# Normalization and splitting between two graph layers, done chunk by chunk over four engines

**Trace summary.** How to read it: one execution, slowest core, us unless ns; L and a number is a source line. 1 busy time by engine, 2 the same in 40 slices (tenths; PEclk the granted TensorE clock), 3 DMA queues, 4 the chain that set the end, 5 groups by cost and what they waited for, 6 DMA issues and landing times. The chain is left out here.

```text
span 5902.8 us, 131170 instructions
## 1 busy us (share of the span) xinstructions
PE 4160.3 (70%) x29794; PEld 3329.6 (56%) x29794; DVE 4722.2 (80%) x10718; ACT 2486.0 (42%) x7406; POOL 4038.2 (68%) x4166
## 2 busy tenths in 40 slices
PE   3233344443444333499999999999999999999997
PEld 2122222222222222387777778777778778778776
DVE  3255566655555557699999999999999999999995
ACT  0000011100000000266666666666666666666663
POOL 4777777777777760477777777777777777777771
PEclk9966666666666666799999999999999999999997
DMA  4222222222222220888888888888888888888882
GB/s 101 45 59 59 64 63 64 58 59 58 59 58 59 56 52 12 188 172 175 173 173 174 174 176 173 174 175 173 173 175 176 173 176 174 173 174 176 175 175 63
DMA packets 629209, 739.44 MB, mean 125 GB/s; under 512 B 383640, under 2 KB 526744, under 8 KB 626808
## 3 DMA queue, kind: packets, MB, share of 16 engines
q0 software_dynamic: 166400, 384.48, 36.9%
q1 hardware_dynamic: 462376, 351.18, 21.2%
HBM read 313.88 MB, written 94.20 MB: 69 GB/s over the span
## 5 line engine op out<-in xcount | busy, mean ns | idle before, releaser
L976 POOL DMA_INDIRECT source<-table,idx_b x1664 | 1722.7, 1035 | 705.9 <-issue 487.3
L458 POOL DMA_INDIRECT rows<-table,idx_c x1664 | 1610.5, 968 | 574.5 <-issue 506.8
L1085 PE MATMUL p_sumb<-prodb,ident 128*128 128x192 f32 x6656 | 1234.7, 328 | 1.1 <-DVE prodb L1288 1.1
L1070 PE MATMUL p_w<-prod,ident 128*128 128x192 f32 x6656 | 1208.8, 330 | 20.4 <-DMA prod<-prod 19.1
L528 PE MATMUL win<-hot,rows 128*35 128x128 f32 x3328 | 651.5, 375 | 755.5 <-DVE hot L764 735.5
L1070 PEld LDWEIGHTS p_w<-prod,ident 128*128 128x128 f32 x6656 | 1096.5, 190 | 120.9 <-DMA prod<-prod 56.0
L1085 PEld LDWEIGHTS p_sumb<-prodb,ident 128*128 128x128 f32 x6656 | 1099.7, 189 | 65.7 <-DVE prodb L1288 1.7
L528 PEld LDWEIGHTS win<-hot,rows 128*35 128x35 f32 x3328 | 500.3, 158 | 975.7 <-issue 615.1
L1048 PE MATMUL p_w<-w_part,hid 96*128 96x512 bf16 (+1 forms) x3328 | 913.5, 356 | 181.8 <-DVE prod L1309 91.5
L776 DVE TENSOR_TENSOR acc<-acc,win 35x128 f32 x1664 | 465.0, 279 | 468.2 <-issue 257.6
L1303 DVE TENSOR_TENSOR prod<-p_w,v 128x768 f32<-128x768 f32 x832 | 789.7, 949 | 6.0 <-PE p_w L1070 6.0
(11 more groups left out here) (172 smaller groups left out, 4058.2 us busy)
## 6 DMA issues: line engine op xcount, KB each, us to landing
prod<-prod POOLq DMA_DIRECT2D x416, 768.0 KB
dst_row<-local_d SPq DMA_DIRECT2D x208, 512.0 KB
hid<-hid_d SPq DMA_DIRECT2D x208, 384.0 KB
hid_d<-high SPq DMA_DIRECT2D x312, 128.0 KB
nodes<-parts_d SPq DMA_DIRECT2D x1664, 24.0 KB
rows<-table,idx_c POOLq DMA_INDIRECT x1664, 2.5
hid_d<-middle SPq DMA_DIRECT2D x208, 128.0 KB
source<-table,idx_b POOLq DMA_INDIRECT x1664
```

Source lines behind the costliest of these rows:

```text
L458: pool.indirect_dma_start(rows[:, s, t], None, table, bass.IndirectOffsetOnAxis(ap=idx_c[:, s, t:t + 1], axis=0)).then_inc(rows_landed[s][ ...
L976: pool.indirect_dma_start(source[:, b, t], None, table1, bass.IndirectOffsetOnAxis(ap=idx_b[:, b, t:t + 1], axis=0)).then_inc(source_lande ...
L1070: mm = pe.matmul(p_suma[:, h * HT * OA:(h + 1) * HT * OA], ident[:], prod[:, h, u], start=(u == 0), stop=(u == 7))
L1085: mm = pe.matmul(p_sumb[:, h * HT * OB:(h + 1) * HT * OB], ident[:], prodb[:, h, :, u, 0:OB], start=(u == 0), stop=(u == 7))
```

**Timings so far.**

- median of 3 runs: 5900.29 us (5899.5 to 5902.77)
- profiled execution: 5904.57 us, span 5902.8 us
- busy share of the span: PE 70%, DVE 80%, ACT 42%, POOL 68%
- the stage between the layers: 2317.8 to 2390.1 us
- to the first store, 2317.8 to 2359.7: DVE busy 34.28, PE 10.64, ACT 1.57, POOL 0.00 us; DMA share 0.11
- splitting, 2359.7 to 2372.3: DVE busy 12.33 us, others 0; DMA share 0.89
- stores alone, 2372.3 to 2390.1: no engine busy; DMA share 1.22

**Reference program.**

```python
def _layernorm(x, axis=-1, eps=1e-05):
    m = jnp.mean(x, axis=axis, keepdims=True)
    v = jnp.var(x, axis=axis, keepdims=True)
    return (x - m) / jnp.sqrt(v + eps)

# _L0_gnn_ref: h = x @ W; attention weights ex over the edges into a node
    out = jax.ops.segment_sum(alpha[:, None] * h[src], dst, num_segments=N)
    return out + bias

x = _layernorm(x + _L0_gnn_ref(x, edge_index, W, att_src, att_dst, bias), axis=-1)
x = _layernorm(x + _L1_gnn_ref(x, src, dst, ...), axis=-1)   # gathers rows of x for both ends of each edge
```

**Patch.** The stage works on seven chunks of fourteen tiles (448 elements on each partition) in a software pipeline. VectorE keeps the division by the denominator (read straight from PSUM), the two reductions, the reciprocals and the two subtractions of the splitting. GpSimd adds bias and x, subtracts the mean and multiplies by the inverse deviation. ScalarE squares, takes the root and makes the three bf16 casts. SyncE issues the three stores of each chunk as that chunk is made, 22 transfers in place of 4. The copy `sums` is gone, and `acc` is declared on 128 partitions and used on 35 as before.

```diff
@@ acc @@
-        acc = layer0.enter_context(nc.sbuf_tensor("acc", [R0, ACC], F32))
+        acc = layer0.enter_context(nc.sbuf_tensor("acc", [P, ACC], F32))
...
-            sums = sb("sums", [P, NN, R0])
             sq = sb("sq", [P, NN, F])
             x1 = sb("x1", [P, NN, F])
-            stat = sb("stat", [P, 4, NN])
+            stat = sb("stat", [P, 6, NN])
             parts3 = sb("parts3", [P, NN, 3 * F], BF16)
             no_part = sb("no_part", [P, 3 * F], BF16)
             p_n = [ps("p_n0"), ps("p_n1")]
-            x_landed, sums_mm, sums_copied, d4, want_sqrt, got_sqrt, x1_made, x1_stored = (
...
+            def chunk(tile, c):
+                return tile[:, c * NG:(c + 1) * NG]
+            def part(c, n):
+                return parts3[:, c * NG:(c + 1) * NG, n * F:(n + 1) * F]
+            def per_node(row, c):
+                return stat[:, row, c * NG:(c + 1) * NG]
+            def spread(row, c):
+                return per_node(row, c).unsqueeze(2).to_broadcast([P, NG, F])
+            def sums(c):
+                return p_n[c % 2][:, 0:NG * R0].rearrange("p (n f) -> p n f", f=R0)
             block = st.enter_context(nc.Block())
             @block.sync
             def _(sp):
                 sp.dma_start(xn[:].rearrange("p n f -> p (n f)"), xN).then_inc(x_landed, 16)
-                sp.wait_ge(x1_made, 1)
-                sp.dma_start(table1.rearrange("(n p) f -> p n f", p=P), x1[:]).then_inc(x1_stored, 16)
-                sp.dma_start(rows_d, x1[:].rearrange("p n f -> p (n f)")).then_inc(x1_stored, 16)
-                sp.wait_ge(x1_made, 2)
-                sp.dma_start(parts_d[0:NN * P].rearrange("(n p) f -> p n f", p=P), parts3[:]).then_inc(x1_stored, 16)
+                sp.wait_ge(none_made, 1)
                 sp.dma_start(parts_d[NN * P:(NN + 1) * P], no_part[:]).then_inc(x1_stored, 16)
-                sp.wait_ge(x1_stored, 64)
+                for c in range(CH):
+                    sp.wait_ge(x1_made, c + 1)
+                    sp.dma_start(table1[c * NG * P:(c + 1) * NG * P].rearrange("(n p) f -> p n f", p=P), chunk(x1, c)).then_inc(x1_stored, 16)
+                    sp.dma_start(rows_d[:, c * NG * F:(c + 1) * NG * F], chunk(x1, c).rearrange("p n f -> p (n f)")).then_inc(x1_stored, 16)
+                    if c >= 1:
+                        sp.wait_ge(low_made, c)
+                        sp.dma_start(parts_d[(c - 1) * NG * P:c * NG * P].rearrange("(n p) f -> p n f", p=P), chunk(parts3, c - 1)
+                                     ).then_inc(x1_stored, 16)
+                sp.wait_ge(low_made, CH)
+                sp.dma_start(parts_d[(CH - 1) * NG * P:CH * NG * P].rearrange("(n p) f -> p n f", p=P), chunk(parts3, CH - 1)
+                             ).then_inc(x1_stored, 16)
+                sp.wait_ge(x1_stored, 16 * (3 * CH + 1))
             @block.tensor
             def _(pe):
-                for g in range(NN // NG):
-                    if g >= 2:
-                        pe.wait_ge(sums_copied, g - 1)
+                for c in range(CH):
+                    if c >= 2:
+                        pe.wait_ge(scaled, c - 1)
                     for j in range(NG):
-                        n = g * NG + j
-                        mm = pe.transpose(p_n[g % 2][:, j * R0:(j + 1) * R0], acc[:, n * P:(n + 1) * P], ident[0:R0, 0:R0])
+                        n = c * NG + j
+                        mm = pe.transpose(p_n[c % 2][:, j * R0:(j + 1) * R0], acc[0:R0, n * P:(n + 1) * P], ident[0:R0, 0:R0])
                     mm.then_inc(sums_mm, 1)
+            @block.gpsimd
+            def _(pool):
+                pool.wait_ge(x_landed, 16)
+                for s in range(CH + 3):
+                    if s < CH:
+                        pool.tensor_tensor(chunk(xn, s), chunk(xn, s), bias_b[:].unsqueeze(1).to_broadcast([P, NG, F]), ALU.add
+                                           ).then_inc(with_bias, 1)
+                        pool.wait_ge(with_bias, s + 1)
+                        pool.wait_ge(scaled, s + 1)
+                        pool.tensor_tensor(chunk(x1, s), chunk(x1, s), chunk(xn, s), ALU.add).then_inc(with_x, 1)
+                    if 0 <= s - 1 < CH:
+                        pool.wait_ge(mean_made, s)
+                        pool.tensor_tensor(chunk(x1, s - 1), chunk(x1, s - 1), spread(0, s - 1), ALU.subtract).then_inc(centred, 1)
+                    if 0 <= s - 3 < CH:
+                        pool.wait_ge(inverted, s - 2)
+                        pool.tensor_tensor(chunk(x1, s - 3), chunk(x1, s - 3), spread(3, s - 3), ALU.mult).then_inc(x1_made, 1)
             @block.scalar
             def _(act):
-                act.wait_ge(want_sqrt, 1)
-                act.activation(stat[:, 0], stat[:, 1], ACT.Sqrt).then_inc(got_sqrt, 1)
+                for s in range(CH + 6):
+                    if 0 <= s - 1 < CH:
+                        act.wait_ge(centred, s)
+                        act.activation(chunk(sq, s - 1), chunk(x1, s - 1), ACT.Square).then_inc(squared, 1)
+                    if 0 <= s - 2 < CH:
+                        act.wait_ge(var_made, s - 1)
+                        act.activation(per_node(2, s - 2), per_node(1, s - 2), ACT.Sqrt).then_inc(rooted, 1)
+                    if 0 <= s - 3 < CH:
+                        act.wait_ge(x1_made, s - 2)
+                        act.activation(part(s - 3, 0), chunk(x1, s - 3), ACT.Copy).then_inc(top_made, 1)
+                    if 0 <= s - 4 < CH:
+                        act.wait_ge(less_top, s - 3)
+                        act.activation(part(s - 4, 1), chunk(sq, s - 4), ACT.Copy).then_inc(mid_made, 1)
+                    if 0 <= s - 5 < CH:
+                        act.wait_ge(less_mid, s - 4)
+                        act.activation(part(s - 5, 2), chunk(sq, s - 5), ACT.Copy).then_inc(low_made, 1)
             @block.vector
             def _(dve):
@@ -143,28 +204,30 @@
                     ins.then_inc(d4, 1)
                     dve.wait_ge(d4, done[0])
-                for g in range(NN // NG):
-                    dve.wait_ge(sums_mm, g + 1)
-                    dve.tensor_copy(sums[:, g * NG:(g + 1) * NG].rearrange("p n f -> p (n f)"), p_n[g % 2][:, 0:NG * R0]
-                                    ).then_inc(sums_copied, 1)
-                dve.wait_ge(sums_copied, NN // NG)
-
-                then(dve.tensor_scalar(stat[:, 2], sums[:, :, ONE], 1.0 / BIG, None, ALU.max))
-                then(dve.reciprocal(stat[:, 3], stat[:, 2]))
-                then(dve.tensor_tensor(x1[:], sums[:, :, 0:F], stat[:, 3].unsqueeze(2).to_broadcast([P, NN, F]), ALU.mult))
-                then(dve.tensor_tensor(x1[:], x1[:], bias_b[:].unsqueeze(1).to_broadcast([P, NN, F]), ALU.add))
-                dve.wait_ge(x_landed, 16)
-                then(dve.tensor_tensor(x1[:], x1[:], xn[:], ALU.add))
-                layernorm(then, dve, got_sqrt, want_sqrt, x1[:], stat, sq[:])
-                dve.sem_inc(x1_made, 1)
-
-                then(dve.memset(no_part[:], 0.0))
-                then(dve.tensor_copy(parts3[:, :, 0:F], x1[:]))
-                then(dve.tensor_tensor(sq[:], x1[:], parts3[:, :, 0:F], ALU.subtract))
-                then(dve.tensor_copy(parts3[:, :, F:2 * F], sq[:]))
-                then(dve.tensor_tensor(sq[:], sq[:], parts3[:, :, F:2 * F], ALU.subtract))
-                then(dve.tensor_copy(parts3[:, :, 2 * F:3 * F], sq[:]))
-                dve.sem_inc(x1_made, 1)
+                dve.memset(no_part[:], 0.0).then_inc(none_made, 1)
+                for s in range(CH + 6):
+                    if s < CH:
+                        dve.wait_ge(sums_mm, s + 1)
+                        then(dve.tensor_scalar(per_node(4, s), sums(s)[:, :, ONE], 1.0 / BIG, None, ALU.max))
+                        then(dve.reciprocal(per_node(5, s), per_node(4, s)))
+                        dve.tensor_tensor(chunk(x1, s), sums(s)[:, :, 0:F], spread(5, s), ALU.mult).then_inc(scaled, 1)
+                    if 0 <= s - 1 < CH:
+                        dve.wait_ge(with_x, s)
+                        then(dve.tensor_reduce(per_node(0, s - 1), chunk(x1, s - 1), AX_X, ALU.add))
+                        dve.tensor_scalar(per_node(0, s - 1), per_node(0, s - 1), 1.0 / F, None, ALU.mult).then_inc(mean_made, 1)
+                    if 0 <= s - 2 < CH:
+                        dve.wait_ge(squared, s - 1)
+                        then(dve.tensor_reduce(per_node(1, s - 2), chunk(sq, s - 2), AX_X, ALU.add))
+                        dve.tensor_scalar(per_node(1, s - 2), per_node(1, s - 2), 1.0 / F, EPS, ALU.mult, ALU.add).then_inc(var_made, 1)
+                    if 0 <= s - 3 < CH:
+                        dve.wait_ge(rooted, s - 2)
+                        dve.reciprocal(per_node(3, s - 3), per_node(2, s - 3)).then_inc(inverted, 1)
+                    if 0 <= s - 4 < CH:
+                        dve.wait_ge(top_made, s - 3)
```

(21 more changed lines are left out.)

**Predicted.** GpSimd was to pace the stage's start and a store backlog its end: 2339 + 30 + 4 + 2 gives 2375 us against 2390, some 15 us less, so 5885 us, range 5874 to 5894 us.

**Effect.** The edit hardly moved the run time (-0.29%).

| | before | after |
|---|---|---|
| median | 5899.93 us (8 runs) | 5882.74 us (8 runs, 5881.02 to 5886.24) |
| ratio to before | | 0.9971, 95% interval 0.9962 to 0.9980 |
| profiled execution, span | 5902.8 us | 5880.1 us |
| the stage between the layers | 72.3 us | 58.0 us |
| first store, counted from the stage's start | 41.9 us | 20.65 us |

The kernel is faster by 17.2 us; the interval makes that 12 to 22 us. In the stage itself the two traces differ by 14.3 us: counted from the stage's start, the stores begin 21.3 us earlier, and from the first store on the stage takes 7.0 us longer.

What follows compares the result with a forecast made beforehand.

Steps and rivals of the forecast that it cites:

- 1.1 us for an operation over 448 elements: GpSimd, slowest engine in the stage: estimated 1.1 us an operation, 4.5 us a chunk, 31 us for seven chunks.
- the landing of x and twelve such operations: Stage's start: GpSimd begins 7.5 us after x's issue, about 2325.3 us; twelve operations later, near 2339 us, first chunk ready.
- the last parts: End of the stage's arithmetic: last bf16 parts ready to store near 2363 us, 9 us earlier than before.
- backlog: End of the stage: stores do not shrink, about 4.3 us of transfer per chunk, so the queue is behind at the end.
- 30 us of transfer work: Stage's stores: their own work taken as 30 us, from 30.4 us between first store and next stage's first load.
- 4 us idle: Store queue between the first chunks: idles some 4 us, because the parts follow two steps later.
- 2 us for the last completion: End of the stage: 2 us added after the stores for the last completion.
- The rival that did not come: GpSimd and VectorE slow each other on shared SBUF operands: 2.4 us per GpSimd operation, 67 us, kernel about 5908 us.

**Why the prediction was right, and where its terms were off.**

The forecast was 5885 us with 5874 to 5894; the kernel took 5882.74 us, 17.2 us less than before.

**The main cause.** The stores overlap with the arithmetic. They begin 20.65 us into the stage in place of 41.9 us, 21.3 us earlier, and the stage takes 37.4 us from there in place of 30.4 us, 7.0 us longer; so it is 14.3 us shorter. That needs both halves of the change. With the four engines kept and the stores issued whole, the kernel took 5899.57 us (ratio 0.9996, 0.9987 to 1.0006, to the kernel before run beside it, 5901.72 us) and the stage 71.98 us against 72.3. With the stores issued chunk by chunk and all passes on VectorE, it took 5901.82 us (ratio 1.0001, 0.9992 to 1.0011) and the stage 74.3 us. Only together do they give 0.9971 (0.9962 to 0.9980). In the second of these kernels the overlap shortened the time after the last cast from 17.8 to 4.25 us, 13.5 us, but seven chunks on one engine, 9.15 us each, brought the last cast 15.5 us later. And the faster arithmetic pays only through what leaves early: its last normalized chunk comes at 42.0 us, no earlier than the whole tile did (41.8 us).

**GpSimd sets the head, with VectorE close behind.** The forecast took 1.1 us for an operation over 448 elements from a product of 384 elements in 984 ns. The 28 operations took 31.2 us, 1.11 us each. The forecast put the landing of x and twelve such operations before the first store, 21.2 us into the stage, and it came at 20.65 us; the last parts were forecast at 45.2 us and were ready at 45.3 us. With GpSimd's addition of the bias left out the stage took 53.6 us in place of 58.0, in one execution, which shows that its head is on the path. The first store then came only 2.9 us earlier, with VectorE busy for 8.79 of the next 9.07 us. That the mean of 1.11 us fits so well is partly luck: undisturbed, the subtraction and the multiplication took 0.94 us, less than forecast, and beside VectorE's subtractions operations took up to 1.56 us. The Trainium skill, "GPSIMD Engine Reference", section 3.1, has an elementwise sum on GpSimd take 1.96 times VectorE's time; in these traces the addition of the bias took 1129 ns on GpSimd and 625 ns on VectorE, 1.8 times.

**The backlog sets the end.** The forecast said that the stores do not shrink and end the stage as a backlog. So it came: 12.8 us pass between the last cast and the next stage with the transfers busy for 92%. With the seven chunked stores of the nodes for the end of the kernel (`rows_d`) left out, the last cast stayed at 45.1 us and the stage ended 3.4 us earlier, in one execution.

**The terms that were mis-sized.** The time from the first store on was put together as 30 us of transfer work, 4 us idle and 2 us for the last completion, 36 us; it was 37.4 us. In the trace before, rows of 128 bytes went at 145 GB/s, the long pieces of `rows_d` at 414 and rows of 192 bytes at 182; from that I estimate 28.2 us of work for all the stores. The DMA shares after the change give 27.3 us (37% of 10.95 us, 84% of 13.70 us and 92% of 12.74 us), though a share is a rough measure: the same bytes summed to 32.8 us before (1.08 of 30.4 us). So the term for the work was some 2 to 3 us too large, since the 30 us had been read from the first store to the next stage's first load, the last completion included, and the 2 us counted it twice. The 4 us idle were too small: idle time and last completion came to 9.2 to 10.1 us where the forecast had 6. Of this, 6.9 us fall before the first parts leave, 31.6 us into the stage, with two chunks of nodes on the queue and nothing else. Part of that is the order of issues in SyncE's program: the third chunk of nodes was ready at 2344.46 us, 1.6 us before the first parts, and had to wait for them; no run tried another order. The two errors nearly cancel, which is luck, and the stage was forecast at 57.2 us and took 58.0.

**The rival that did not come.** Slower operations by contention between GpSimd and VectorE were feared at 2.4 us each. The contention is there, at a far smaller size: VectorE's second subtraction took 1.54 us while GpSimd was at work and 0.62 us at the end of the stage with GpSimd quiet, and GpSimd's addition of x 1.31 us on average against 1.13 us for its addition of the bias.

**What stays open.** The stage explains 14.3 of the 17.2 us. The 3 us left are inside the interval of the ratio. The two profiled executions differ by 22.7 us: 3.4 us before the stage, 14.3 in it and 5.0 behind it. In six profiled executions the stage's start, behind an untouched layer, lay between 2314.4 and 2320.4 us, and from its end to the kernel's end it took 3504.9 to 3512.7 us; such differences are as large as what is left.

**What to carry to other kernels.**

Ask of a pipelined stage when its first piece is ready to leave and whether pieces then come faster than they are carried away; when the last piece is ready matters little where stores are the tail. Here chunked stores with all passes on VectorE, and four engines with whole stores, were each worth nothing that the runs could tell from noise, and together 17 us, so a half that fails by itself is not yet refuted. Once a backlog of stores ends the stage, what still shortens it is an earlier head or less to store: the stage took 4.5 us less with GpSimd's addition of the bias left out, and 3.4 us less with 1568 of 5488 KB of stores left out. Ask too whether a chunk that is ready waits in the issue order behind one that is not.

**What the runs showed of the hardware that was not expected.**

Some tiny instructions on VectorE grew by more than their own size while GpSimd worked beside it. Two pieces of the timeline of the kernel after the change, one with a scaling of 14 elements, one with the subtractions of bf16 parts:

```profile
2328.91 1.13 POOL L170 TENSOR_TENSOR x<-x,xn 128x448 f32<-128x448 f32 x1
2329.03 1.03 DVE L221 TENSOR_SCALAR stat<-stat 128x14 f32<-128x14 f32 x1
...
2345.62 1.55 POOL L170 TENSOR_TENSOR x<-x,xn 128x448 f32<-128x448 f32 x1
2345.64 0.56 DVE L227 TENSOR_TENSOR sq<-x,parts 128x448 f32<-128x448 f32 x1
...
2346.12 1.54 DVE L230 TENSOR_TENSOR sq<-sq,parts 128x448 f32<-128x448 f32 x1
...
2347.14 1.32 POOL L173 TENSOR_TENSOR x<-x,stat 128x448 f32<-128x448 f32 x1
```

The scaling of 14 elements took 1.03 us, and 0.59 us on average over the seven chunks; in the kernel with all passes on VectorE it took 0.17 us. It ends at 2330.06 us, just after GpSimd's addition (2330.04 us). The subtraction that starts at 2346.12 us ends 0.49 us after GpSimd's addition (2347.17 us), as if it had stood still until then, and GpSimd's next operation takes 1.32 us in place of 0.94. In these rows the two engines take turns rather than share. Not every instruction does: VectorE's reductions took 0.60 to 0.62 us throughout, beside GpSimd as alone. The Trainium skill, "SBUF — State Buffer", section "SBUF: two separate sides", describes the port pair that both engines use as an exclusive lock held for a whole instruction; these ends agree with it. Over the stage VectorE's second subtractions took 8.4 us, in place of 4.4 us in the kernel with all passes on VectorE.

The cost of cutting passes was larger than expected, too: with all passes on VectorE, eighteen short instructions a chunk kept it busy for 58.5 us in the stage, against 46.6 us for whole passes in the kernel before, with the seven copies out of PSUM, 4.7 us, already saved.
